# Histogram of the edge sources: groups of 25 tiles, spread over the set-up and both attention stages

**Profiler page.** The page is one execution under the profiler, slowest core; times in us unless marked ns, Lnnn a source line. Parts: engine busy times, 40 slices in busy tenths (PEclk is TensorE's granted clock), DMA queues, the critical chain, the costliest instruction groups (busy, mean ns, idle before and its releaser), DMA issues. The chain is left out here.

```text
span 32086.3 us, 175260 instructions
## 1 busy us (share of the span) xinstructions
PE 8722.4 (27%) x51513; PEld 7630.6 (24%) x51513; DVE 9038.5 (28%) x14193; ACT 1975.2 (6%) x4862; POOL 24041.3 (75%) x20100
## 2 busy tenths in 40 slices
PE   0000002000000544444444444253444434400003
PEld 0000001000000433333333333153444434200003
DVE  1434342111111433333333333121211211333332
ACT  0000000000000100000000000011111111000000
POOL 4777774777775788888888888778888885477776
PEclk8555555555555655555555555576766765655556
DMA  2111110111111111111111111222222221466664
GB/s 70 27 31 26 31 31 17 24 27 27 25 27 17 11 11 11 11 11 11 11 11 11 11 11 10 26 18 11 11 13 11 13 9 13 135 205 205 205 205 135
DMA packets 2303050, 1387.99 MB, mean 43 GB/s; under 512 B 1185165, under 2 KB 2149090, under 8 KB 2285106
## 3 DMA queue, kind: packets, MB, share of 16 engines
q0 software_dynamic: 1385008, 606.86, 17.6%
q10 hardware_dynamic: 814800, 576.02, 5.7%
q1 hardware_dynamic: 102450, 195.27, 1.8%
HBM read 666.59 MB, written 710.23 MB: 43 GB/s over the span
## 5 line engine op out<-in xcount | busy, mean ns | idle before, releaser
L1031 POOL DMA_INDIRECT acc<-column_sums,sum_rows x6250 | 10340.4, 1654 | 1936.4 <-issue 1879.5
L643 POOL DMA_INDIRECT gathered<-gat_table,src_index x6250 | 6507.6, 1041 | 2053.6 <-issue 2053.6
L1793 POOL DMA_INDIRECT gathered<-message_table,src_index x3125 | 3047.7, 975 | 985.3 <-issue 985.3
L1216 POOL DMA_INDIRECT gathered<-sheaf_table,src_index x3125 | 3009.4, 963 | 1026.4 <-issue 1025.5
L972 PE MATMUL column_sum<-edge_values,equal_src 128*128 128x16 f32 x6250 | 1363.6, 358 | 4837.7 <-ACT column_sums L1010 3395.3
L972 PEld LDWEIGHTS column_sum<-edge_values,equal_src 128*128 128x128 f32 x6250 | 1424.7, 332 | 4852.0 <-issue 3403.4
L498 PE MATMUL transposed<-ident,last_rows 128*128 128x128 f32 (+3 forms) x5 | 2.2, 441 | 8764.1 <-DVE sums L530 8764.1
L498 PEld LDWEIGHTS transposed<-ident,last_rows 128*128 128x128 f32 (+3 forms) x5 | 0.7, 149 | 8765.4 <-DVE sums L530 8765.4
L690 DVE TENSOR_TENSOR scores<-alpha_dst,gathered 128x375 f32<-128x375 f32 (+1 forms) x50 | 35.9, 719 | 6198.6 <-DMA gathered<-gat_table,src_index 6198.6
L985 DVE TENSOR_TENSOR equal_src<-src_row,src_chunk 128x512 f32<-128x512 f32 (+1 forms) x800 | 543.3, 679 | 4302.3 <-PE src_row L956 4289.0
L956 PE MATMUL src_row<-ident,src_chunk 128*128 128x128 f32 x6250 | 1559.5, 429 | 0.0
(11 more groups left out here) (344 smaller groups left out, 16606.0 us busy)
## 6 DMA issues: line engine op xcount, KB each, us to landing
message_rows<-gathered ACTq DMA_DIRECT2D x250, 1600.0 KB, 10.5
gathered<-gat_table,src_index POOLq DMA_INDIRECT x6250
acc<-column_sums,sum_rows POOLq DMA_INDIRECT x6250, 3.1
gat_rows<-scanned ACTq DMA_DIRECT2D x25, 3375.0 KB, 10.7
gat_rows<-scanned ACTq DMA_DIRECT2D x25, 2125.0 KB, 7.0
start_values<-starts SPq DMA_DIRECT2D x50, 1062.5 KB, 5.0
gathered<-sheaf_table,src_index POOLq DMA_INDIRECT x3125, 2.4
gathered<-message_table,src_index POOLq DMA_INDIRECT x3125, 2.9
```

The lines of the kernel that those rows point to most:

```text
L643: g.indirect_dma_start(G[b][:, j, :], None, tab, bass.IndirectOffsetOnAxis(ap=IX[b][:, j:j + 1], axis=0)).then_inc(s_g[b], 16)
L1031: g.indirect_dma_start(self.acc[s * PER_SET + i], bass.IndirectOffsetOnAxis(ap=o.IXS[b][:, j:j + 1], axis=0), o.SV[b][:, j, :], None, comp ...
L1216: g.indirect_dma_start(G[b][:, j, :], None, self.tab17, bass.IndirectOffsetOnAxis(ap=IX[b][:, j:j + 1], axis=0)).then_inc(s_g[b], 16)
L1793: g.indirect_dma_start(G[b][:, j, :], None, self.qtab, bass.IndirectOffsetOnAxis(ap=IX[b][:, j:j + 1], axis=0)).then_inc(s_g[b], 16)
```

**Starting point.**

- time before, median of 3: 32078.72 us (32068.82 to 32082.64)
- profiled execution: its own time; its span: 32088.07 us; 32086.3 us
- busy share of the span: PE 27%, DVE 28%, ACT 6%, POOL 75%
- gathers of both stages (L643), POOL: 6507.6 us busy, 2053.6 us idle ahead of them, all of it "issue"
- VectorE's wait for gathers at the scores (L690): 6198.6 us in 50 chunks
- store of a chunk's rows, issue to landing: 10.7 us in the first stage, 7.0 us in the second
- stretch 691 to 5130 us (first stage): DVE 1815.02 us busy, POOL 3361.46 us busy
- stretch 5600 to 9830 us (second stage): DVE 554.78 us busy, POOL 3180.06 us busy

**Computes.**

```python
h = relu(layernorm(x))
x = x + L0(h, [src, dst], ...)     # two attentions, then a linear layer
h = relu(layernorm(x))
x = x + L1(h, [src, dst], ...)
...
def _gat_layer(x, src, dst, W, a_s, a_d, b, heads, outc):   # called with 3 heads, then with 1
    h = (x @ W).reshape(N, heads, outc)
    e = leaky_relu((h * a_s).sum(-1)[src] + (h * a_d).sum(-1)[dst], 0.2)
    m = segment_max(e, dst, num_segments=N)
    p = exp(e - m[dst])
    z = segment_sum(p, dst, num_segments=N)
    return segment_sum(h[src] * (p / (z[dst] + 1e-16))[:, :, None], dst, num_segments=N) ...
...
# in L1:
deg = zeros(n).at[src].add(ones_e).at[dst].add(ones_e)
deg_inv_sqrt = 1.0 / sqrt(maximum(deg, 1e-05))
```

**Patch.** The 3125 tiles of the histogram are counted in 125 groups of 25 instead of 625 groups of 5. Of these, 25 groups are built in the set-up, while its gathers run; two follow each chunk of the first stage and two each chunk of the second, now behind the chunk's last operation instead of ahead of its sums. The one-hots read the indices that the set-up loaded, and the buffers live until the end of layer 0. The read-out of the counts moves behind the second stage. The mask `neg` is built for each chunk instead of for all 3125 columns at a stage's start, and S2 shares the memory of S1.

```diff
+CG = 25
+CG_SETUP = 25
+CG_STAGE = 2
...
                     v.tensor_copy(idx[:], part[:]).then_inc(s_i, 1)
                     for s in range(3):
                         a = s * q3
+                        for n in range(4 * s, 4 * s + 4):
+                            self.onehots(v, w, n, n % 2)
...
                     v.tensor_copy(idx2[:], blk_[:]).then_inc(s_i, 1)
+                    for n in range(12, CG_SETUP):
+                        self.onehots(v, w, n, n % 2)
                     v.wait_ge(s_g3, 16 * (NT + 1))
...
+
+                @block.tensor
+                def _(pe):
+                    for n in range(CG_SETUP):
+                        self.count_pe(pe, n, n % 2)
...
+    def count_buffers(self):
+
+        cb = self.counting
+        self.low = self.sb("src_low_bits", [P, CG], I32, cb)
+        self.lowf = self.sb("src_low", [P, CG], BF16, cb)
+        self.highf = self.sb("src_high", [P, CG], BF16, cb)
+        self.iota_b = self.sb("iota_bf", [P, P], BF16, cb)
+        self.OL = [self.sb(f"low_onehot{i}", [P, CG, P], BF16, cb) for i in range(2)]
+        self.OH = [self.sb(f"high_onehot{i}", [P, CG, NT], BF16, cb) for i in range(2)]
+        self.hist = self.ps("histogram", [P, 512], cb)
+        self.s_oh = self.sem("onehots_ready", cb)
+        self.s_ohu = self.sem("onehots_used", cb)
+        assert EP == CG * (CG_SETUP + 2 * CG_STAGE * NCH) and CG_SETUP % 2 == 1 and CG_STAGE == 2
+
+    def onehots(self, v, w, n, i):
+
+        idx = self.sidx[:, ds(n * CG, CG)]
+        w(v.tensor_scalar(self.low[:], idx, P - 1, None, ALU.bitwise_and))
+        w(v.tensor_copy(self.lowf[:], self.low[:]))
+        w(v.tensor_scalar(self.low[:], idx, 7, None, ALU.logical_shift_right))
+        w(v.tensor_copy(self.highf[:], self.low[:]))
+        if not first(n, 2):
+            v.wait_ge(self.s_ohu, n - 1)
+        v.tensor_tensor(self.OL[i][:], bcast(self.iota_b[:].unsqueeze(1), [P, CG, P]),
+                        bcast(self.lowf[:].unsqueeze(2), [P, CG, P]), ALU.is_equal)
+        w(v.tensor_tensor(self.OH[i][:], bcast(self.iota_b[:, 0:NT].unsqueeze(1), [P, CG, NT]),
+                          bcast(self.highf[:].unsqueeze(2), [P, CG, NT]), ALU.is_equal))
+        v.sem_inc(self.s_oh, 1)
+
+    def count_pe(self, pe, n, i):
+
+        pe.wait_ge(self.s_oh, n + 1)
+        for j in range(CG):
+            last = pe.matmul(self.hist[:, 0:NT], self.OL[i][:, j, :], self.OH[i][:, j, :],
+                             start=first(n, 1) and j == 0, stop=False, skip_group_check=True)
+        last.then_inc(self.s_ohu, 1)
...
+    def src_degree(self):
+
+        nc = self.nc
+        hp = self.hist
+        with ExitStack() as c:
+            cnt = self.sb("counts", [P, NT], F32, c)
...
+                @block.vector
+                def _(v):
+                    v.wait_ge(self.s_ohu, EP // CG)
+                    v.tensor_copy(cnt[:], hp[:, 0:NT]).then_inc(s1, 1)
+                    v.wait_ge(s2, 1)
+                    v.tensor_copy(cT[0:NT, :], hp[0:NT, P:2 * P]).then_inc(s1, 1)
...
-    def gat_edges(self, tab, WT, heads, F, starts, rows, ad_col, histogram):
+    def gat_edges(self, tab, WT, heads, F, starts, rows, ad_col, counted):
...
-            neg = sb("neg", [P, EP])
+            neg = sb("neg", [P, CH])
...
-            if histogram:
-                LO = sb("src_low_bits", [P, CH], I32)
-                LOf = sb("src_low", [P, CH], BF16)
-                HIf = sb("src_high", [P, CH], BF16)
-                io = sb("iota_bf", [P, P], BF16)
-                ioi = sb("iota_int", [P, P], I32)
-                HG = 5
-                OL = [sb(f"low_onehot{b}", [P, HG, P], BF16) for b in range(2)]
-                OH = [sb(f"high_onehot{b}", [P, HG, NT], BF16) for b in range(2)]
-                hp = self.ps("histogram", [P, 512], c)
...
-                    v.tensor_scalar(neg[:], self.same[:], 1.0, BIG, ALU.subtract, ALU.mult)
...
-                    def count_src(k, b, w, idx):
-
-                        w(v.tensor_scalar(LO[:], idx, P - 1, None, ALU.bitwise_and))
-                        w(v.tensor_copy(LOf[:], LO[:]))
-                        w(v.tensor_scalar(LO[:], idx, 7, None, ALU.logical_shift_right))
-                        w(v.tensor_copy(HIf[:], LO[:]))
-                        for q in range(CH // HG):
-                            n = k * (CH // HG) + q
-                            ob = (b * (CH // HG) + q) % 2
-                            if not first(k, 1) or q >= 2:
-                                v.wait_ge(s_ohu, n - 1)
-                            a = q * HG
-                            v.tensor_tensor(OL[ob][:], bcast(io[:].unsqueeze(1), [P, HG, P]),
-                                            bcast(LOf[:, a:a + HG].unsqueeze(2), [P, HG, P]), ALU.is_equal)
-                            v.tensor_tensor(OH[ob][:], bcast(io[:, 0:NT].unsqueeze(1), [P, HG, NT]),
-                                            bcast(HIf[:, a:a + HG].unsqueeze(2), [P, HG, NT]), ALU.is_equal).then_inc(s_oh, 1)
 
                     def compute(k, b):
                         w = Chain(v, s_v, w0.n + k * K[0] if not first(k, 1) else w0.n)
-                        sm, ng = self.same[:, ds(k * CH, CH)], neg[:, ds(k * CH, CH)]
+                        sm, ng = self.same[:, ds(k * CH, CH)], neg[:]
                         m = k * 8 + 16 - 8 * b if not isinstance(k, int) else 16 * (k // 2 + 1)
+                        w(v.tensor_scalar(ng, sm, 1.0, BIG, ALU.subtract, ALU.mult))
                         v.wait_ge(s_st[b], m)
...
@@ -697,8 +745,6 @@
                         w(v.tensor_tensor(X[:, 0], M[b][:, :, 0:CH], bcast(ng.unsqueeze(1), [P, heads, CH]), ALU.add))
                         v.tensor_tensor(X[:, 0], X[:, 0], M[b][:, :, 1:1 + CH], ALU.subtract)
                         v.tensor_tensor(X[:, 1], EE[:], M[b][:, :, 1:1 + CH], ALU.subtract).then_inc(s_e, 1)
-                        if histogram:
-                            count_src(k, b, w, IX[b][:])
                         v.wait_ge(s_x, k + 1)
...
                         v.sem_inc(s_used, 1)
+                        for i in range(CG_STAGE):
+                            self.onehots(v, w, k * CG_STAGE + (counted + i), (counted + i) % 2)
                         if first(k, 1):
                             K[0] = w.n
...
-                if histogram:
-                    @block.tensor
-                    def _(pe):
-                        def count(k, b):
-                            for q in range(CH // HG):
-                                n = k * (CH // HG) + q
-                                ob = (b * (CH // HG) + q) % 2
-                                pe.wait_ge(s_oh, n + 1)
-                                for j in range(HG):
-                                    last = pe.matmul(hp[:, 0:NT], OL[ob][:, j, :], OH[ob][:, j, :],
-                                                     start=first(k, 1) and q == 0 and j == 0,
-                                                     stop=False, skip_group_check=True)
-                                last.then_inc(s_ohu, 1)
-                        chunks(pe, NCH, 3, count)
...
-            if histogram:
-
...
+                @block.tensor
+                def _(pe):
+                    def count(k, b):
+                        for i in range(CG_STAGE):
+                            self.count_pe(pe, k * CG_STAGE + (counted + i), (counted + i) % 2)
+                    chunks(pe, NCH, 3, count)
...
-                self.gat_edges(tab1, 6 + D, 3, D, self.starts3, rows1, 3 + D, True)
+                self.gat_edges(tab1, 6 + D, 3, D, self.starts3, rows1, 3 + D, CG_SETUP)
...
-            S2 = sb("S2", [P, NT, F2])
+            S2 = S1[:].rearrange("p t f -> p (t f)")[:, 0:NT * F2].rearrange("p (t f) -> p t f", f=F2)
...
-                self.gat_edges(tab2, F2 + 2, 1, F2, self.starts1, rows2, F2 + 1, False)
+                self.gat_edges(tab2, F2 + 2, 1, F2, self.starts1, rows2, F2 + 1, CG_SETUP + CG_STAGE * NCH)
+                self.src_degree()
...
 def four_layers(nc, t, out):
     with ExitStack() as ctx:
         k = Kernel(nc, ctx, t, out)
-        k.setup()
-        for layer in (k.layer0, k.layer1, k.layer2, k.layer3):
+        with ExitStack() as counting:
+            k.counting = counting
+            k.setup()
+            k.layer_norm()
+            k.layer0()
+        for layer in (k.layer1, k.layer2, k.layer3):
             k.layer_norm()
             layer()
 
```

More of the change, by code:

```diff
@@ L144, in setup @@
         self.tail = sb("last_rows", [P, HID])
+        self.count_buffers()
         self.starts3 = self.dram("starts3", (E + NP, 3))
@@ L158, in setup @@
             pf = sb("iota_part", [P, 1], F32, c)
+            ibi = sb("iota_int", [P, P], I32, c)
             zer = sb("zeros", [P, 2048], F32, c)
@@ L201, in _ @@
                     g.iota(pi[:], pattern=[[0, 1]], base=0, channel_multiplier=1).then_inc(s_pool, 1)
-                    g.wait_ge(s_pool, 4)
```

(63 more changed lines are left out.)

**Predicted.** GpSimd's serial gathers were taken to bound the attention stages, VectorE mattering where it holds them up and at stage ends. Losses of 600 us, less 75 us gained, plus 7 us gave about +530 us: 32605 us, range 32430 to 32730.

**Effect.** Slower: a run takes 1.6% more time than it did.

The changed kernel took 32593.83 us in the median (32575.07 to 32615.04), the kernel before 32071.5 us (32041.46 to 32084.58): 522 us or 1.64% slower, ratio 1.0164 with a 95% interval of 1.0153 to 1.0175. The profiled execution took 32597.38 us, its span is 32595.5 us.

What follows compares the result with a forecast made beforehand.

Steps and rivals of the forecast that it cites:

- one gather pass in a group: Beside a group's long one-hots, one gather passes in about 6.2 us where five passed before.
- What bounds the stages: Both attention stages: GpSimd's 6250 serial gathers set the pace, 0.94 us each plus 0.30 us issue; VectorE waits.
- The main cause: Set-up and attention stages: one-hot operations five times as long, 3.5 and 2.7 us, hold GpSimd's gathers up.
- a gather that needs two gaps between operations: Gathers beside VectorE: none gets through during a two-input operation, and finishing one needs two gaps between operations.
- The price of a group: Each group of one-hots, 6.2 us back to back, loses about 4.8 us of gathers.
- 120 us were forecast: Set-up: 25 groups beside gathers of the same kind cost 120 us.
- 480 us were forecast: Attention stages: a hundred groups of long one-hots cost 480 us.
- 45 us for the old one-hots: First stage: the old short one-hots' delay of 0.07 us on 625 gathers goes, gaining 45 us.
- 30 us for the end of the first stage: Last chunk of the first stage: 25 pairs, some 33 us, no longer precede its store; 30 us gained.
- the end of the second stage and the read-out: New groups add about 7 us at the second stage's end; rebuilt mask and moved read-out cost a few us.
- The way in which the forecast could have failed: Attention stages and set-up: long bf16 comparisons do not block gathers, only gains stay, about 32010 us; chance of faster 0.06.

**Why the prediction was right.**

The forecast was 32605 us, and 32594 us was measured, 522 us more than before. The cause that was forecast is the one that the runs show: the long one-hot operations hold GpSimd's gathers back. That the forecast came within 11 us is luck: it let one gather pass in a group where two pass, it took a group to be shorter than it is, and a slower level of all gathers was missing from it; these nearly cancelled.

1. *What bounds the stages.* GpSimd's gathers set the pace, and VectorE's work counts only where it holds them up. Right: the set-up became longer by 116 us and the two stages by 185 and 243 us although VectorE still waited for gathers, 6702 us at its scores alone (6199 us before).
2. *The main cause.* Long one-hot operations with two SBUF inputs hold the gathers back. Shown from three sides. With short operations in the new places the kernel took 32150 us instead of 32594 us. With long operations in the old place, none of them moved, it took 32461 us instead of 32068 us. With the long operations in the new places, but one of their two inputs in PSUM, it took 32087 us, within 0.2% of the kernel before, and the gathers beside them went from 2.3 to 4.3 us back to 0.95 us.
3. *How a gather is held.* The prediction read the old trace as a gather that needs two gaps between operations, so that one passes in a group instead of five. Wrong: a gather ends 0.83 us after the end of the one operation that held it, while the next runs, and two pass in a group. In the rows of the old trace that it was read from, both readings gave nearly the same moment, since the operation that followed was only 0.48 us long.
4. *The price of a group.* 4.8 us were forecast for a group of 6.2 us. In the set-up 4.5 to 4.6 us were measured (198 gathers took 114 us longer over 25 groups, 120 us were forecast). For the stages, the changed kernel with an iota put back (point 6) tells it, as its undisturbed gathers last as long as before: there the first stage was 156 us longer than before, beside the 47 us that the old one-hots had cost, and the second 215 us longer, together 418 us, where 480 us were forecast. Of these, 399 us stand at gathers beside the one-hots, 4.0 us for each of 100 groups; of the rest, 14 us stand at gathers beside the second stage's products, and the last 5 us were not followed up. That the price came so near, with two gathers passing instead of one, is luck: each group now has four short conversions of its own and takes 7.2 to 7.4 us, not 6.2 us. Where groups followed one another without conversions, the loss was 3.5 us for each.
5. *What is gained.* 45 us for the old one-hots were forecast, about 47 us measured; 30 us for the end of the first stage, 32 us measured (102.6 to 70.5 us from the last gather to the first row of the nodes). For the end of the second stage and the read-out, 7 us and a few were forecast; the same stretch there went from 44.0 to 58.7 us. From that last gather to the end of the program, though, the changed kernel needed 3.5 us less, so these 15 us are made up for later; where, was not followed up.
6. *The term that was not seen.* The change moved an iota of GpSimd from the start of the first stage into the set-up, and since then each undisturbed gather of both attention stages takes 955 ns instead of 944 ns. With an iota put back at that place the kernel took 32528 us instead of 32594 us: 66 us of the 522 us come from this.

The sum with the measured sizes: 114 + 418 - 47 - 32 + 15 + 66 = 534 us, against 522 us measured; the 12 us left over are less than the spread of the runs (40 us).

The way in which the forecast could have failed, that bf16 comparisons do not block gathers as an f32 product does, did not come about: both held gathers back. What mattered for the one-hots is where their inputs lie.

**What to carry to other kernels.**

Where GpSimd issues indirect transfers all the time, the idle time of VectorE is not free: a gather that starts beside an operation with two SBUF inputs is held to the end of that operation, whether it lasts 2.7 or 4.7 us, while beside pairs of 0.82 and 0.66 us gathers still came every 1.31 us. So merging such operations into longer ones slows the gathers, though VectorE itself needs less time. Look at single gathers in the timeline beside VectorE's operations; a busy share of 28% for VectorE, before and after, says nothing of this. A constant input that can be kept in PSUM can take the conflict away: here that placement was worth 507 us (32594 to 32087 us) at the same length of the operations. With the iota put back as well, which was not run, about 32020 us can be estimated from the two runs (32087 less 66 us).

**What was not expected of the hardware.**

The duration of an indirect gather has two levels, 944 and 955 ns in the median, and an iota on GpSimd ahead of the stage's gathers moved it from the upper to the lower, where it stayed for 6250 gathers. An iota is not enough by itself: the set-up of both kernels has iotas in its first 2 us, and its undisturbed gathers, some 170 us later, last 955 ns in the median. Nor is it the only thing that does so: in the changed kernel the level falls without one, within layer 1, as its gathers shortly before and shortly after 11580 us show (minimum and median in ns):

```profile
L1231 POOL DMA_INDIRECT gathered<-sheaf_table,src_index x159: 951/955/4455, 11100.2 to 11313.8; - x159
...
L1231 POOL DMA_INDIRECT gathered<-sheaf_table,src_index x119: 940/944/4238, 11577.2 to 11747.3; - x119
```

What changes in GpSimd was not tried and stays open.
